# Sending a tile's two scatters as a pair that waits for the pair in front

## The diff under test

In the loop over tiles, the first scatter (`k` = 0) waits for both scatters of the tile in front, and the second (`k` = 1) for none.

```diff
@@ -1885,7 +1885,8 @@
             q.wait_ge("zeroed")
             for i in range(NT):
                 for k in range(2):
-                    q.wait_ge(f"sent{k}", i - 1)
+                    for j in range(2 - 2 * k):
+                        q.wait_ge(f"sent{j}", i - 1)
                     e.indirect_dma_start(
                         out=DX, out_offset=bass.IndirectOffsetOnAxis(ap=SLOT[:, k, i:i + 1], axis=0),
                         in_=XNA[:, i, :], in_offset=None).then_inc(*q.land(f"sent{k}", i))
```

## What the kernel has to compute

```python
logits = x @ gate_w
top_v, top_i = jax.lax.top_k(logits, K)              # K = 2 of E = 8
top_p = jax.nn.softmax(top_v, axis=-1)
combine = jnp.zeros((T, E), x.dtype).at[jnp.arange(T)[:, None], top_i].add(top_p)
g = jnp.einsum('th,ehi->tei', x, Wg)
u = jnp.einsum('th,ehi->tei', x, Wu)
d = jnp.einsum('tei,eih->teh', jax.nn.silu(g) * u, Wd)
expert_out = jnp.einsum('te,teh->th', combine, d)
shared = jax.nn.silu(x @ Sg) * (x @ Su) @ Sd
return (expert_out + shared).reshape(b, s, h)
```

## The kernel as it stood

| what | us |
|---|---|
| time, median of 3 runs (lowest to highest) | 813.74 (811.7 to 816.11) |
| profiled execution: its own time, its span | 810.14, 808.3 |
| TensorE busy | 688.3 (85% of the span) |
| GpSimd busy | 309.4 (38%) |
| 32 scatters into `sorted_x`, busy on GpSimd | 31.0 (0.968 each) |
| first and last of them start at | 130.3 and 179.9 |
| issue to landing of one, lowest / median / highest | 2.4 / 2.5 / 6.5 |
| granted clock, 180 to 182 / 184 to 186 / 188 to 190 us | 1.00 / 0.50 / 1.00 |

### One profiled run, no edit

How to read it: one execution, slowest core, us unless ns; L and a number is a source line. 1 busy time by engine, 2 the same in 40 slices (tenths; PEclk the granted TensorE clock), 3 DMA queues, 4 the chain that set the end, 5 groups by cost and what they waited for, 6 DMA issues and landing times.

```text
span 808.3 us, 14154 instructions
## 1 busy us (share of the span) xinstructions
PE 688.3 (85%) x4526; PEld 611.9 (76%) x4526; DVE 415.7 (51%) x1615; ACT 276.6 (34%) x620; POOL 309.4 (38%) x322
## 2 busy tenths in 40 slices
PE   3877879988999999999997988887980799989836
PEld 2656668988999999999997887855650699978724
DVE  3998957222332332643843474485410366668733
ACT  2546642211111111323122212333330477766610
POOL 2333412660101111000333426335546277777770
PEclk9989968999999999999999899999995799999978
DMA  8999997228677667746866662355662677788966
GB/s 253 395 311 261 253 254 201 91 93 299 225 221 242 211 218 243 238 168 197 293 218 209 218 209 90 121 171 165 205 218 100 207 239 249 237 295 286 376 242 244
DMA packets 93535, 181.23 MB, mean 224 GB/s; under 512 B 9857, under 2 KB 54998, under 8 KB 93182
## 3 DMA queue, kind: packets, MB, share of 16 engines
q1 hardware_dynamic: 78048, 138.67, 55.2%
q0 software_dynamic: 13344, 38.68, 12.7%
q10 hardware_dynamic: 2046, 2.71, 1.1%
HBM read 134.07 MB, written 65.62 MB: 247 GB/s over the span
## 4 chain that ended last, share of the span: by engine, by line
PE 42%; DMA 26%; DVE 16%; issue 8%; POOL 6%; ACT 1%; SPq 0%; DVEq 0%; POOLq 0%; ACTq 0%
PE PB L620 15%; DMA rows_in<-MEM 14%; PE PB L657 8%; DMA sorted_x<-MEM,SLOT 6%; PE PB L827 4%; PE PB L818 4%; POOL rows_out L1948 3%; PE PB L806 2%; DMA X<-in_x 2%; DMA MEM<-rows_out 2%; POOL rows_in L1909 1%; PE PB L634 1%; DVE M L1275 1%; DVE WK L1266 1%; DMA rows_out<-WS,MEM 1%
## 5 line engine op out<-in xcount | busy, mean ns | idle before, releaser
L620 PE MATMUL PB<-XT,MEM 128*128 128x128 f32 x1584 | 188.1, 278 | 0.3 <-issue 0.3
L620 PEld LDWEIGHTS PB<-XT,MEM 128*128 128x128 f32 x1584 | 183.7, 194 | 0.7 <-issue 0.5
L1909 POOL DMA_INDIRECT rows_in<-MEM x96 | 94.5, 985 | 97.8 <-DMA rows_in<-MEM 80.9
L1898 POOL DMA_INDIRECT sorted_y<-WK x36 | 34.7, 965 | 218.2 <-DVE WK L1480 216.0
L657 PE MATMUL PB<-MEM,WK 128*128 x432 | 100.4, 382 | 4.0 <-DVE MEM L1656 2.6
L657 PEld LDWEIGHTS PB<-MEM,WK 128*128 128x128 f32 x432 | 80.1, 192 | 14.1 <-issue 4.6
L944 ACT ACTIVATE XT<-PB 128x256 f32<-128x256 f32 x52 | 19.9, 382 | 152.1 <-PE PB L602 152.1
L1948 POOL DMA_INDIRECT rows_out<-WS,MEM x58 | 57.3, 988 | 31.4 <-issue 16.2
L827 PE MATMUL PB<-MEM,WK 128*128 x228 | 60.7, 390 | 9.1 <-DVE WK L1822 8.9
L1948 POOL DMA_INDIRECT rows_out<-MEM x56 | 55.3, 987 | 17.1 <-issue 15.6
L806 PE MATMUL PB<-CC,MEM 128*128 128x128 f32 x228 | 35.2, 278 | 27.3 <-DMA MEM<-rows_in 27.3
(11 more groups left out here) (280 smaller groups left out, 1219.5 us busy)
## 6 DMA issues: line engine op xcount, KB each, us to landing
MEM<-in_w SPq DMA_DIRECT2D x36, 896.0 KB, 7.2
rows_in<-in_consts SPq DMA_DIRECT2D x32, 600.0 KB, 12.7
MEM<-in_w SPq DMA_DIRECT2D x36, 512.0 KB, 4.2
MEM<-rows_in SPq DMA_DIRECT2D x58, 300.0 KB
MEM<-rows_out SPq DMA_DIRECT2D x16, 768.0 KB, 8.3
MEM<-in_w SPq DMA_DIRECT2D x32, 256.0 KB, 3.3
MEM<-in_w SPq DMA_DIRECT2D x2, 3072.0 KB, 18.9
sorted_x<-MEM SPq DMA_DIRECT2D x1, 5070.0 KB, 40.0
```

What stands on the lines that cost most here:

```text
L620: t = e.matmul(o[:, to:to + P], UPW[m][i % (3 - m)][:, k, c * P:(c + 1) * P], XT[:, n % 2, k, :], start=(k == 0), stop=(k == 1))
L1898: e.indirect_dma_start(out=DY, out_offset=bass.IndirectOffsetOnAxis(ap=DEST[:, i:i + 1], axis=0), in_=YS[:, i % 2, :], in_offset=None).the ...
L1909: e.indirect_dma_start(out=DX1, out_offset=bass.IndirectOffsetOnAxis(ap=SLOT1[:, i, j:j + 1], axis=0), in_=XR[:, i, :], in_offset=None).th ...
```

## A guess before measuring

The prediction took the kernel as TensorE-bound for most of its length, with TensorE idle 5.08 us for the last scatter. It summed 813.7 + 19 (longer scatters) + 0.5 (clock) = 833 us, range 828 to 838.

## On the chip

The edit cost 3.0% of the run time.

| | before | after |
|---|---|---|
| time, median of 10 runs each | 811.64 us | 836.55 us |
| ratio, 95% interval | | 1.0298, 1.0267 to 1.0328 |
| span of the profiled execution | 808.3 us | 839.9 us |
| first to last start of the 32 scatters | 49.6 us | 72.5 us |
| TensorE idle before the first sorted block | 5.08 us | 28.01 us |

The change makes the kernel slower by 24.9 us. The kernel before had 813.74 us in the three runs that were known ahead of the prediction, and 811.64 us in ten. These are the changed kernel's rows that answer to the earlier trace rows, from the timeline. Columns: start us, us, engine, line, operation, and the idle time before it with its releaser.

What follows compares the result with a forecast made beforehand.

Steps and rivals of the forecast that it cites:

- the lost overlap: Scatter loop: the 1.27 us between a pair's issues adds to each tile, 3.99 us instead of 2.72; 19 us over 15 steps.
- the path: Before the first sorted block: TensorE already idles 5.08 us for the last scatter, so every added microsecond lengthens the wait.
- the time from a landing to the next issue: Scatter loop: the next scatter starts about 0.25 us after a landing, within the 3.99 us for each tile.
- the starting point: Scatter loop before the change: 2.72 us for each tile, in a kernel of 813.7 us.
- the clock: TensorE after the gap: clock falls to 0.5 as before; 0.5 us in the sum, at most about 1 us.
- the way to the other side: Scatter pairs: second lands together with first, tile stays 2.7 us, time 814 us; chance of within 0.5% 0.05.

## Afterwards

### Why the prediction was right, and what its sum left out

**The cause.** The change made the 32 scatters of sorted rows last 22.9 us longer (49.6 to 72.5 us from first to last start), and TensorE stood idle for 28.0 us instead of 5.1 before its first sorted block, 22.9 us more. The medians differ by 24.9 us (811.64 to 836.55): the loop now waits for the later of a tile's two landings, and with two waits in front of one scatter. These two things make the stage longer, and runs that had one of them alone price them (each ratio is to the kernel before in the same comparison):

| waits of a tile's scatters | for each tile | ratio to before |
|---|---|---|
| one wait, for the first landing of the tile in front | 2.7 us | 0.9988 (0.9957 to 1.0019) |
| two waits, but with the first scatter's issue inside the landing time | 3.19 us | 1.0082 (1.0052 to 1.0111) |
| one wait, for the second landing | 3.97 us | 1.0181 (1.0147 to 1.0216) |
| two waits, for both landings (the change) | 4.46 us | 1.0298 (1.0267 to 1.0328) |

The larger part is the lost overlap: with a single wait for the second landing the kernel is 15.5 us slower than before (824.53 against 809.04), and a tile takes 1.25 us more. The rest comes with the second wait: two waits with the overlap kept made it 6.3 us slower (815.38 against 809.04), and a tile 0.46 us longer.

**Right: the path.** The prediction said that TensorE already waits for the last scatter, by 5.08 us, so that every microsecond added to the scatters is added to the time. The stage grew by 22.9 us and the gap by 22.9 us.

**Right: the lost overlap.** It said that the 1.27 us between a tile's two issues no longer lie inside a landing time but ahead of it, 1.27 us for each of 15 steps. With the wait for the first landing alone, the pairs still sent back to back, a tile took 2.7 us and the loss was gone; with the wait for the second alone it took 3.97 us, the 3.99 of the prediction.

**Missed: the time from a landing to the next issue.** The prediction's sum had 1.27 us of issue, 2.47 of landing and 0.25 to the next issue for each tile. It took the 0.25 us from rows in which a scatter has one wait in front of it. With two it is 0.75 us. The chain of waits has 0.71 us there in the changed kernel, 0.27 with one wait for the second landing (also where GpSimd had stood for 2.32 us), and 0.71 again when both waits stand in front of the other scatter (where it had stood for 0.96). Why the second wait costs this, the runs leave open. A tile took 4.46 us and not 3.99: 15 x 0.47 = 7 us that the sum did not have. The Trainium skill says in "Perfetto Trace Analysis", under "Identifying Dependency Chains", that instructions waiting on multiple engines may get semaphore instructions in front of them, which hold the additional waits. Here both waits are for transfers that GpSimd sent, and the trace shows such instructions: the changed kernel and the one with both waits in front of the second scatter have 14169 instructions, those with one wait in front of a scatter 14154, which is 15 fewer, one for each tile that waits.

**Missed, and the other way: the starting point.** The prediction reckoned from a steady 2.72 us for each tile before, and added 1.27 us to each of 15 steps. The profiled execution of before needed 48.3 us for its 15 steps from first scatter to first scatter (130.29 to 178.60), 7.5 us more than 15 x 2.72 = 40.8. The changed one needed 71.2 us, 4.3 more than 15 x 4.46 = 66.9. So 3.2 us of what the pairing cost did not show between the two profiles: 19.1 + 7.0 - 3.2 = 22.9. The two misses partly cancel in this sum. How much longer landings add differs from profile to profile (1.4 to 7.5 us over 15 steps), so the 3.2 us is what these two executions had, and no effect of the change that is shown. The median ended 3.6 us above the predicted 833 us, inside the range of 828 to 838, and some of this closeness is luck: the prediction started from 813.7 us, the median of three runs, where ten runs gave 811.64. It forecast an increase of 19.5 us, and the measured one is 24.9, so the change itself was missed by 5.4 us.

**Right: the clock is a small term.** It was put at 0.5 us in the sum, and at most about 1. TensorE stood still from 183.0 us; its granted clock is 0.50 (1.2 GHz) from 188 us on, and at 212 to 214 us still. Before, it stood from 179.4 us, and the clock was 0.50 at 184 to 186 us and 1.00 (2.4 GHz) again from 188. The 24 matmuls of the shared expert that come first took 4.58 us where they took 3.91 before. That is 0.7 us. It does not grow with the gap: they took 5.04 us behind the gap of 19.6 us (one wait, for the second landing) and 5.08 behind one of 6.2 (two waits, overlap kept).

**Fallen: the way to the other side.** It was that a pair's second scatter might land together with the first one, so that a tile stays at 2.7 us and the time at 814. In the changed kernel the second scatter's landing mostly took 2.4 to 2.5 us from its own issue, as before. The Trainium skill's "DMA: Bandwidth & Descriptors", section "Anatomy of one DMA — SWDGE (gpsimd) path", puts a fixed part of about 2.0 us on each such transfer and a part that grows with its bytes; for 128 x 260 x 4 = 133 KB this makes an estimate of 2.3 us, and the trace's 2.4 to 2.5 comes near it; single landings took up to 4.7 us in the changed kernel. That another transfer can run in that time is what this kernel lives on: with each pair waiting for the pair *two* tiles in front, scatters left every 1.27 us, the median landing was still 2.5 us, and the kernel took 0.9956 (0.9927 to 0.9984) of the time before, with no gap left on TensorE ahead of the first sorted block.

### What to carry to other kernels

When transfers of 2.5 us are issued 1.27 us apart, ask of each wait which landing it names: the wait for the older of two transfers hides the second issue, the wait for the younger adds it to every round. Count the waits in front of an instruction that will have to stand, as two of them cost 0.45 to 0.5 us more for each round here than one; where they are already met they cost nothing that shows. And look at the engine behind the stage first: here a gap of 5 us was the whole gain that a faster loop could bring (with scatters every 1.27 us it brought 2.7, from 809.04 to 806.38), while a slower loop was paid in full.

### What was not expected of the hardware

With two waits in front of one indirect DMA of GpSimd, and GpSimd standing for the later landing, the chain has 0.71 us between that landing and the issue; with one wait it has 0.27 us. The older of the two landings need not be late for this: with both waits in front of the second scatter, the older scatter left at 169.10 us and so landed at about 171.5 (an estimate from the median of 2.4 us), before GpSimd had sent the scatter of 172.29, and the 0.71 us from 173.50 was there all the same. With both waits met beforehand the issues follow each other with the same 0.30 us between them as without any wait.
